# A graph layer with a mixture of experts: TensorE's chunk loop written out, ScalarE's loop of six chunks, and the carries in two scans

## Chip, cores and metric

The kernel runs on one core of one Trainium2 chip. The metric is the device time of one launch in microseconds (us), the median of the runs. TensorE is called PE in the profile, its weight loads PEld, VectorE is DVE, ScalarE is ACT, GpSimd is POOL, and SyncE, which only starts transfers here, is SP.

## What is computed

Two layers on 3750 nodes with 256 features and 60000 edges, sorted by target node:

```python
# layer 1: relational graph attention, R = 8 relations, H = 4 heads of 64
feat = einsum('ni,rhid->rnhd', layernorm(x), conv_weights)
e = leaky_relu(sum(feat[type, src] * attn_l[type]) + sum(feat[type, dst] * attn_r[type]), 0.2)
alpha = exp(e - segment_max(e, dst)) / segment_sum(exp(...), dst)
x = x + segment_sum(alpha * feat[type, src], dst) + h_bias
# layer 2: 8 experts, the 2 best of each node, 256 -> 256 -> 256
t = layernorm(x)
x = x + t + sum over experts of combine[:, e] * (gelu(t @ w1[e] + b1[e]) @ w2[e] + b2[e])
```

## The kernel before

**Two stages.** The first (up to about 340 us) computes all node rows for all relations (L515), stores them to HBM, and builds the tables of the edges. It is not touched. The second runs over the edges and the experts together.

**Slots, chunks, turns.** The edges lie in 528 slots of 128 edges, in order of their target. A chunk is 24 slots, so there are 22 chunks. A turn is 3 chunks (DEPTH), one for each of the buffers G_first, G_second and G_third, called b = 0, 1, 2. There are 7 turns, 0 to 6, and one last chunk. The targets are cut into 30 windows of 128 nodes. The sums of a window are what the experts need.

**What a chunk needs.** GpSimd gathers the 24 rows sets of a chunk from HBM, one indirect DMA a slot, in halves of 12 (L957, each half begins with a small index copy, L954). For each slot VectorE writes a one-hot matrix OH of the targets (`places`, L1382, four slots at a time). The rows are multiplied by their attention weights: the first 16 slots by VectorE (`weigh`, L1392, four slots at a time), the last 8 by ScalarE (L1259, 32 small activations). TensorE then adds each slot into the sums of its open window (`add_slot`, L1033). Where a window ends within the chunk (a bit of `fresh`), a branch closes the cell, and ScalarE copies it out (`copy_cell`, L1192).

**The weights of the next chunk** are made while the slots of this one are summed. It is a chain through three engines, whose TensorE links are four small steps, `turn_logits`, `turn_ends`, `turn_carries` and `turn_weights`:

1. `logits` (VectorE, L1323 and L1326), then `turn_logits` (TensorE, L1040) turns them.
2. `row_maxima` (VectorE, L1333 and L1334): a running maximum in each slot, forward and backward, then `turn_ends` (TensorE, L1046 and L1047) turns the ends of the slots into one row.
3. `carries` (VectorE, L1341 to L1356): a scan over the 24 slots for each head and direction, eight scans of 24 elements, carries the maxima from slot to slot. ScalarE's `rescale` takes an exponential (L1205), and `turn_carries` (TensorE, L1053 and L1056) turns the carries back.
4. `shifted` (VectorE, L1361 to L1374): the scans again with the carries, and the logits minus the maxima. ScalarE's `weights` takes the exponential (L1209), `turn_weights` (TensorE, L1062) turns it, and ScalarE copies it beside the gathered rows (L1211). Behind it VectorE can begin to `weigh` the next chunk.

**The order within a chunk** is written out by hand on each engine. TensorE has a step behind q = 2, 5, 8 and 11 of its twelve pairs of slots:

```python
if q % 3 == 2 and not last:
    steps[q // 3](c + 1)
```

That is behind slots 6, 12, 18 and the last. It also loads a register for the next chunk from memory behind q = 9 (`load_cells`). ScalarE copies the breaks and flags of the next chunk (`breaks`, L1199 and L1201, the flags are 4 x 24 values), weighs its 8 slots, and then copies cells, with `rescale` at q = 8 and `weights` at q = 11. VectorE does logits, places 2, weigh 3, places 3, row maxima, places 4 and 5, carries, shifted, then places 0 and 1 and weigh 0 of the next chunk, merges a window that crosses the chunks (L1530 to L1538), and weighs 1 and 2.

**Windows.** Behind each chunk with b = 0 or 1 a pair of windows goes through the experts (`window`: L1073 up, Gelu L1227, L1087 down, VectorE adds L1415). Behind b = 2 there is none, so the next turn's first chunk follows at once.

**The loops.** TensorE, ScalarE and GpSimd run a loop on the engine, `with eng.Fori(0, TURNS) as i`, with the 3 chunks of a turn as its body. So each of them jumps back between b = 2 and b = 0. VectorE's seven turns are written out, one behind the other.

## Time and profile before

| | |
|---|---|
| median of 3 runs | 1170.03 us (1167.75 to 1173.96) |
| the profiled execution | 1171.73 us |
| its span, first to last instruction | 1169.9 us |
| PE busy | 1019.7 us (87%) |
| DVE busy | 785.1 us (67%) |
| POOL busy | 597.0 us (51%) |
| ACT busy | 493.0 us (42%) |
| mean granted TensorE clock | 0.949 of full speed |

Busy shares are means over the span. PE's busy time has slow stretches in it, since the same matmul counts for more at a lower clock. The rest that lies between 340 us and the end is where this change works. A row of the timeline reads: start, length, engine, line, operation, count, and in brackets the idle time in front of it with what ended it. "issue" is idle time that no event in the profile explains.

### The profile page before, as it was taken

To read this page: it belongs to the slowest core of one execution; us is meant where nothing else is said; L and a number is where in the kernel's file an instruction comes from. 1 tells how busy PE (TensorE), PEld (TensorE's weight loads), DVE (VectorE), ACT (ScalarE), POOL (GpSimd) and SP (SyncE) were. 2 spreads that over 40 slices of the span, in tenths; PEclk is the share of its full clock that TensorE was granted. 3 is DMA by queue.
4 is the path that set the end of the run, shared out by engine and by line. 5 is a ranking of instruction groups with operands and counts; after the bars stand their busy time and mean duration, and the time that the engine had idled before them with its cause. 6 is when DMAs were issued, how large, how long until landed. Compare 5 with 4: busy or idle time off the path is not lost.

```text
span 1169.9 us, 20772 instructions
## 1 busy us (share of the span) xinstructions
PE 1019.7 (87%) x4654; PEld 749.9 (64%) x4655; DVE 785.1 (67%) x2139; ACT 493.0 (42%) x1472; POOL 597.0 (51%) x610
## 2 busy tenths in 40 slices
PE   7798999997024897999899899979998998999898
PEld 3355455553012685878687687858786886778687
DVE  6947499997057666676766776676767667765552
ACT  5355322222030554355553545443555536354532
POOL 1123000001678777777877677677758776750000
PEclk9999999999557898999999999989999998999999
DMA  8655667675393343344343334333433433380000
GB/s 282 181 175 198 199 219 260 237 265 179 96 259 102 98 117 101 100 112 124 84 119 101 95 94 116 109 93 98 116 90 86 123 96 94 93 99 4 12 10 7
DMA packets 74368, 147.52 MB, mean 126 GB/s; under 512 B 23258, under 2 KB 48000, under 8 KB 70896
## 3 DMA queue, kind: packets, MB, share of 16 engines
q0 software_dynamic: 25664, 71.30, 24.2%
q1 hardware_dynamic: 34127, 42.60, 11.4%
q10 hardware_dynamic: 14432, 31.95, 7.7%
q8 instruction: 59, 0.97, 0.4%
q14 instruction: 86, 0.70, 0.2%
HBM read 105.77 MB, written 40.05 MB: 125 GB/s over the span
## 4 chain that ended last, share of the span: by engine, by line
PE 63%; issue 4%; POOL 2%; DVE 2%; ACT 1%; DMA 0%; ACTq 0%; DVEq 0%; POOLq 0%
PE psh L1033 22%; PE ph L1073 18%; PE py L1087 18%; POOL G_second L957 2%; PE psW L1107 1%; PE psW L1123 1%; DVE G_first L1392 1%; PE psW L1116 1%; PE psS L1053 1%; ACT G_second L1259 1%; PE psW L1102 0%; PE psS L1040 0%; DMA G_second<-node_rows,ir 0%; ACT G_first L1211 0%; PE psS L1056 0%
## 5 line engine op out<-in xcount | busy, mean ns | idle before, releaser
L515 PE MATMUL psf<-wsb,xnT 128*128 128x512 f32 x480 | 233.3, 613 | 1.0 <-DMA wsb<-_L_gnn_conv_weights_dram 1.0
L1073 PE MATMUL ph<-hacc,w1s 128*128 (+1 forms) x960 | 228.2, 383 | 1.7 <-issue 1.7
L1087 PE MATMUL py<-w2s,hT 128*128 128x256 f32 x960 | 224.4, 379 | 0.0
L957 POOL DMA_INDIRECT G_third<-node_rows,ir x168 | 196.3, 1169 | 49.8 <-issue 48.4
L1415 DVE SCALAR_TENSOR_TENSOR xo<-py,comb,xo 128x256 f32 (+1 forms) x240 | 105.3, 479 | 166.3 <-PE py L1087 159.8
L1227 ACT ACTIVATE hT<-ph,b1s 128x256 f32<-128x256 f32 x240 | 100.2, 468 | 233.3 <-PE ph L1073 233.3
L1087 PEld LDWEIGHTS py<-w2s,hT 128*128 128x128 f32 x960 | 182.5, 190 | 24.7
L1073 PEld LDWEIGHTS ph<-hacc,w1s 128*128 128x128 f32 x960 | 176.8, 190 | 30.7 <-issue 9.0
L957 POOL DMA_INDIRECT G_second<-node_rows,ir x168 | 169.3, 1008 | 49.4 <-issue 47.1
L957 POOL DMA_INDIRECT G_first<-node_rows,ir x168 | 168.6, 1004 | 49.1 <-issue 45.4
L1033 PE MATMUL psh<-G_first,OH 128*128 128x260 f32 x384 | 112.8, 447 | 36.3 <-issue 29.2
L460 ACT COPY fsb<-psf 128x512 f32<-128x512 f32 x120 | 70.2, 585 | 147.1 <-PE psf L515 146.3
L515 PEld LDWEIGHTS psf<-wsb,xnT 128*128 128x128 f32 x480 | 84.0, 193 | 66.7 <-issue 64.7
L1033 PEld LDWEIGHTS psh<-G_first,OH 128*128 128x128 f32 x384 | 79.6, 220 | 62.5 <-issue 49.9
L378 POOL DMA_INDIRECT G_first<-node_rows,ir x24 | 22.7, 947 | 180.9 <-DMA node_rows<-fsb 173.9
L1033 PE MATMUL psh<-G_second,OH 128*128 128x260 f32 x336 | 86.8, 401 | 7.0 <-issue 6.2
L1033 PE MATMUL psh<-G_third,OH 128*128 128x260 f32 x336 | 83.8, 393 | 7.3 <-issue 6.8
L1382 DVE TENSOR_TENSOR OH<-iota_f,dloc 128x512 f32<-128x512 f32 x132 | 86.4, 681 | 0.0
L1033 PEld LDWEIGHTS psh<-G_second,OH 128*128 128x128 f32 x336 | 61.2, 194 | 25.7 <-issue 17.3
L1033 PEld LDWEIGHTS psh<-G_third,OH 128*128 128x128 f32 x336 | 60.0, 190 | 24.7 <-issue 17.1
L1259 ACT ACTIVATE G_first<-G_first 128x64 f32<-128x64 f32 x256 | 61.9, 332 | 1.8 <-DVE hacc L1538 1.8
L1040 PE MATMUL psS<-ident,elog 128*96 128x128 f32 x22 | 6.7, 304 | 55.6 <-DVE elog L1326 55.6
(249 smaller groups left out, 1242.7 us busy)
## 6 DMA issues: line engine op xcount, KB each, us to landing
node_rows<-fsb ACTq DMA_DIRECT2D x24, 1040.0 KB, 4.7
dlb<-slot_targets SPq DMA_DIRECT2D x33, 512.0 KB, 4.3
node_rows<-fsb ACTq DMA_DIRECT2D x5, 1024.0 KB, 6.5
residual_rows<-xt SPq DMA_DIRECT2D x5, 768.0 KB, 4.6
xin<-residual_rows SPq DMA_DIRECT2D x15, 256.0 KB, 3.6
out_dram<-xo SPq DMA_DIRECT2D x14, 256.0 KB
xt<-in_x_dram SPq DMA_DIRECT2D x4, 768.0 KB, 6.3
G_first<-node_rows,ir POOLq DMA_INDIRECT x192
```

What stands on the lines that cost most here:

```text
L378: eng.indirect_dma_start(G_first[:, j, :], None, feat_rows, bass.IndirectOffsetOnAxis(ap=ir2[:, j // HALF, j % HALF:j % HALF + 1], axis=0) ...
L460: eng.copy(fsb[:, b, 2 * c:2 * c + 2, 0:D], feature_bank(t, c)[:, :].rearrange("p (r d) -> p r d", r=2)).then_inc(s_fa, 1)
L515: mm = eng.matmul(feature_bank(t, c)[:, :], xnT[:, t % TR, k, :], wsb[:, k, 2 * c:2 * c + 2, :].rearrange("p r d -> p (r d)"), start=(k == ...
L957: eng.indirect_dma_start(G[q // 2][:, q % 2 * HALF + j, :], None, feat_rows, bass.IndirectOffsetOnAxis(ap=ir2[:, q, j:j + 1], axis=0))\
L1033: eng.matmul(bank_of(at), OH[:, j, :], G[b][:, j, :], start=first, stop=final)\
L1053: eng.matmul(psI[:, 2:2 + H], onesr[:, :], downe[:, :], start=True, stop=True)
L1073: mm = eng.matmul(ph[e % 2][:, hh * J * P:(hh + 1) * J * P] .rearrange("p (j n) -> p j n", j=J), w1s[:, k, e, hh * P:(hh + 1) * P], hacc[: ...
L1087: mm = eng.matmul(py[e % 2][:, j * D:(j + 1) * D], hT[:, e % 2, hh, j, :], w2s[:, hh, e, :], start=(hh == 0), stop=(hh == KD - 1))
L1227: eng.activation(hT[:, e % 2, hh, :, :].rearrange("p j n -> p (j n)"), ph[e % 2][:, hh * J * P:(hh + 1) * J * P], ACT.Gelu, bias=b1s[:, e, ...
L1259: ws = eng.activation(G[b][:, j, h * HD:(h + 1) * HD], G[b][:, j, h * HD:(h + 1) * HD], ACT.Copy, scale=G[b][:, j, D + h:D + h + 1])
L1382: eng.tensor_tensor(OH[:, 4 * q:4 * q + 4, :], iota_f[:, :].unsqueeze(1).to_broadcast([P, 4, P]), dloc[:, bass.ds(c * C + 4 * q, 4)].unsqu ...
L1415: eng.scalar_tensor_tensor(acc, py[e % 2][:, j * D:(j + 1) * D], comb[:, bass.ds(r * J + j, 1), e], acc, ALU.mult, ALU.add).then_inc(s_ya, 1)
```

## The change

TensorE's `Fori` over the turns becomes a Python loop, so that all 21 chunks stand one behind the other in its code. ScalarE's loop has three turns of six chunks, and the last turn stands behind it. The four TensorE steps go behind q = 2, 4, 7 and 10, that is slots 6, 10, 16 and 22, and ScalarE's two places follow them. On VectorE `row_maxima` goes ahead of places 3, and `carries` ahead of places 5. The eight scans of 24 elements become two of 100, over all heads, with a separating column of -BIG for each head, in PSUM (`psR`), in `flc` and in `begs`. The carry from chunk to chunk is copied into the separating column of `psR`. ScalarE's copy of the flags writes 4 x 4 x 24 values in place of 4 x 24.

```diff
-            flc = sb("flc", [1, 4, C], F32, c4)
+            flc = sb("flc", [1, 4, H, C + 1], F32, c4)
...
-            begs = sb("begs", [1, H, C + 1], F32, c4)
+            begs = sb("begs", [1, H * (C + 1) + 2], F32, c4)
...
-            psE, psR, psI, psX = psS[:, 0:P], psS[:, P:P + 2 * HC], psS[:, 320:326], psS[:, 328:328 + HC]
+            psE, psR, psI, psX = psS[:, 0:P], psS[0:1, P:P + 2 * (HC + H)], psS[:, 328:334], psS[:, 336:336 + HC]
+            psR = psR.rearrange("p (n h s) -> p n h s", n=2, h=H)
...
+            TURN_AT = (2, 4, 7, 10)
...
-                        eng.transpose(psR[0:1, 0:HC], fw[:, P - 1:P], ident[0:HC, 0:HC])
-                        eng.transpose(psR[0:1, HC:2 * HC], bw[:, 0:1], ident[0:HC, 0:HC]).then_inc(s_t2, 1)
+                        eng.transpose(psR[:, 0, :, 1:C + 1], fw[:, P - 1:P], ident[0:HC, 0:HC])
+                        eng.transpose(psR[:, 1, :, 1:C + 1], bw[:, 0:1], ident[0:HC, 0:HC]).then_inc(s_t2, 1)
...
-                            if q % 3 == 2 and not last:
-                                steps[q // 3](c + 1)
+                            if q in TURN_AT and not last:
+                                steps[TURN_AT.index(q)](c + 1)
...
-                    with eng.Fori(0, TURNS) as i:
+                    for i in range(TURNS):
                         for b in range(DEPTH):
                             chunk(i * DEPTH + b, b)
...
-                        eng.copy(flc[:, :, :], flag[:, :, bass.ds(c * C, C)]).then_inc(s_bf, 1)
+                        eng.copy(flc[:, :, :, 1:C + 1], flag[:, :, bass.ds(c * C, C)].unsqueeze(2)
+                                 .to_broadcast([1, 4, H, C])).then_inc(s_bf, 1)
...
-                            if q == 8:
+                            if q == TURN_AT[2]:
                                 rescale(c + 1)
-                            if q == 11:
+                            if q == TURN_AT[3]:
                                 weights(c + 1, (b + 1) % DEPTH)
...
-                    with eng.Fori(0, TURNS) as i:
-                        for b in range(DEPTH):
-                            chunk(i * DEPTH + b, b)
+                    with eng.Fori(0, TURNS // 2) as i:
+                        for b in range(2 * DEPTH):
+                            chunk(i * (2 * DEPTH) + b, b % DEPTH)
+                    for b in range(DEPTH):
+                        chunk((TURNS - 1) * DEPTH + b, b)
...
-                        for h in range(H):
-                            step(eng.tensor_tensor_scan(ends[:, h, 1:C + 1], flc[:, 1, :], psR[0:1, h * C:(h + 1) * C],
-                                                        ends[:, h, 0:1], ALU.add, ALU.max))
-                            step(eng.tensor_tensor_scan(begs[:, h, C - 1::-1], flc[:, 2, ::-1],
-                                                        psR[0:1, HC + h * C:HC + (h + 1) * C][:, ::-1], -BIG,
-                                                        ALU.add, ALU.max))
+                        step(eng.tensor_tensor_scan(flat(ends), flat(flc[:, 1, :, :]), flat(psR[:, 0, :, :]),
+                                                    -BIG, ALU.add, ALU.max))
+                        step(eng.tensor_tensor_scan(begs[:, HC + H - 1::-1], flat(flc[:, 2, :, :])[:, ::-1],
+                                                    flat(psR[:, 1, :, :])[:, ::-1], -BIG, ALU.add, ALU.max))
...
-                        eng.wait_ge(s_e3, c + 1)
-                        step(eng.tensor_copy(ends[:, :, 0:1], ends[:, :, C:C + 1]))
...
+                        step(eng.tensor_copy(psR[:, 0, :, 0], ends[:, :, C]))
...
                         weigh(c, b, 3)
-                        places(c, 3)
                         if not last:
                             row_maxima(*ahead)
+                        places(c, 3)
                         places(c, 4)
-                        places(c, 5)
                         info = eng.value_load(chunk_info[0:1, bass.ds(c, 1)], min_val=0, max_val=2 ** 15 - 1)
                         if not last:
                             carries(*ahead)
+                        places(c, 5)
+                        if not last:
                             shifted(*ahead)
```

## Rows read from the trace of the kernel before

**Rows 1.** The page: the chain that ended last, shares of the span

```profile
PE 63%; issue 4%; POOL 2%; DVE 2%; ACT 1%; DMA 0%; ACTq 0%; DVEq 0%; POOLq 0%
```

**Rows 2.** The waits: who waited for what, us in total, times, longest

```profile
PE psh L1033 <- issue: 42.3, 46, 3.7
...
ACT bkc L1199 <- issue: 24.4, 8, 3.9
```

**Rows 3.** Timeline of PE, turn 1 to 2, then turn 5 to 6

```profile
556.23 0.25 PE L1062 MATMUL psS<-ident,wrow 96*128 96x96 f32 x1
560.02 0.70 PE L1033 MATMUL psh<-G_first,OH 128*128 128x260 f32 x2 [3.54 <-issue]
...
574.72 0.25 PE L1062 MATMUL psS<-ident,wrow 96*128 96x96 f32 x1
...
983.64 0.25 PE L1062 MATMUL psS<-ident,wrow 96*128 96x96 f32 x1
...
1004.53 0.25 PE L1062 MATMUL psS<-ident,wrow 96*128 96x96 f32 x1
```

**Rows 4.** Timeline of DVE and ACT, the same change of turn

```profile
556.88 1.23 DVE L1392 TENSOR_TENSOR G_first<-G_first 128x1024 f32<-128x1024 f32 x1 [0.27 <-ACT G_first L1211]
...
560.89 0.30 ACT L1199 CAST bkc<-brkt 96x129 f32 x1 [3.71 <-issue]
...
561.26 7.74 ACT L1259 ACTIVATE G_first<-G_first 128x64 f32<-128x64 f32 x32
561.29 0.25 DVE L1323 TENSOR_TENSOR eraw<-G_second,er_all 128x96 f32<-128x96 f32 x1
```

**Rows 5.** Stretches: length, busy by engine, then clock, DMA share, GB/s

```profile
560.00:565.40 5.40, 5.21 (x15) 3.84 (x16) 4.14 (x7) 4.51 (x20) 4.49 (x4) 0.68 0.27 73
...
1092.50:1094.50 2.00, 0.00 (x1) 0.01 (x1) 1.64 (x4) 0.63 (x2) 0.00 (x0) 1.00 0.00 0
```

**Rows 6.** Timeline of PE at the last chunk, behind the loop's end

```profile
1094.50 0.70 PE L1033 MATMUL psh<-G_first,OH 128*128 128x260 f32 x2 [2.07 <-DVE G_first L1392]
```

**Rows 7.** Groups by line: busy us, mean ns, idle before

```profile
L1382 DVE TENSOR_TENSOR OH<-iota_f,dloc 128x512 f32<-128x512 f32 x132 | 86.4, 681 | 0.0
...
L1343 DVE TENSOR_TENSOR_SCAN begs<-flc,psS 1x24 f32<-1x24 f32 x88 | 14.7, 167 | 0.0
...
L1334 DVE TENSOR_TENSOR_SCAN bw<-bkc,psS 96x128 f32<-96x128 f32 x22 | 8.5, 388 | 0.0
...
L1201 ACT CAST flc<-flag 1x96 f32 (+1 forms) x22 | 5.8, 265 | 0.0
```

**Rows 8.** Timeline of ACT, DVE and PE, one chunk behind a window

```profile
605.50 7.74 ACT L1259 ACTIVATE G_second<-G_second 128x64 f32<-128x64 f32 x32
...
607.95 0.25 DVE L1323 TENSOR_TENSOR eraw<-G_third,er_all 128x96 f32<-128x96 f32 x1
...
614.57 0.30 ACT L1205 ACTIVATE downe<-down_m,zrow 1x4 f32<-1x4 f32 x1 [1.08 <-DVE down_m L1354]
...
615.71 0.16 DVE L1361 COPY inc<-psS 96x2 f32<-96x2 f32 x1 [0.88 <-PE psS L1056]
...
617.62 0.40 ACT L1209 ACTIVATE wrow<-wrow,zrow 96x128 f32<-96x128 f32 x1 [0.69 <-DVE wrow L1374]
...
618.06 1.58 PE L1033 MATMUL psh<-G_second,OH 128*128 128x260 f32 x6 [1.16 <-issue]
...
619.48 0.25 PE L1062 MATMUL psS<-ident,wrow 96*128 96x96 f32 x1
```

**Rows 9.** Timeline of POOL: two starts of a half, 12 halves apart

```profile
453.71 0.23 POOL L954 TENSOR_TENSOR ir<-el_idx,zero_i 128x12 int32<-128x12 int32 x1
...
656.95 0.21 POOL L954 TENSOR_TENSOR ir<-el_idx,zero_i 128x12 int32<-128x12 int32 x1 [4.97 <-PE psh L1033]
```

**Rows 10.** Timeline of DVE: logits on G_second in turns 1 and 6

```profile
456.67 0.26 DVE L1323 TENSOR_TENSOR eraw<-G_second,er_all 128x96 f32<-128x96 f32 x1 [5.15 <-DMA G_second<-node_rows,ir]
...
988.69 0.25 DVE L1323 TENSOR_TENSOR eraw<-G_second,er_all 128x96 f32<-128x96 f32 x1
```

More of the change, by code:

```diff
@@ L1015, in _ @@
                 def _(eng):
-                    eng.wait_ge(s_z, 2)
+                    eng.wait_ge(s_z, 3)
                     cell = eng.alloc_register("open_cell")
@@ L1178, in _ @@
                 def _(eng):
-                    eng.wait_ge(s_z, 2)
+                    eng.wait_ge(s_z, 3)
                     cell = eng.alloc_register("copied_cell")
@@ L1307, in _ @@
                     eng.reg_mov(done, 0)
-                    K = 15
-                    eng.memset(ends[:, :, 0:1], -BIG).then_inc(s_st3, 1)
-                    eng.memset(begs[:, :, C:C + 1], -BIG).then_inc(s_st3, 1)
-                    eng.wait_ge(s_z, 2)
+                    K = 9
+                    eng.memset(begs[:, :], -BIG)
+                    eng.memset(flc[:, :, :, :], -BIG).then_inc(s_z, 1)
+                    eng.memset(psR[:, :, :, :], -BIG).then_inc(s_st3, 2)
+                    eng.wait_ge(s_z, 3)
                     n = [0]
@@ L1317, in step, with flat @@
                         n[0] += 1
+                    def flat(a):
+                        return a.rearrange("p h s -> p (h s)")
                     def logits(c, b, i):
@@ L1346, in carries @@
-                        eng.wait_ge(s_st3, c * K + n[0] + 2)
-                        step(eng.tensor_tensor(down_m[:, :], ends[:, :, 0], begs[:, :, 0], ALU.max))
-                        step(eng.tensor_tensor(incr[:, 0, :, :], ends[:, :, 0:C],
-                                               flc[:, 0:1, :].to_broadcast([1, H, C]), ALU.add))
-                        step(eng.tensor_tensor(incr[:, 1, :, :], begs[:, :, 1:C + 1],
-                                               flc[:, 3:4, :].to_broadcast([1, H, C]), ALU.add))
@@ L1352, in carries @@
-                        eng.wait_ge(s_st3, c * K + n[0] + 2)
+                        step(eng.tensor_tensor_scan(flat(ends), flat(flc[:, 1, :, :]), flat(psR[:, 0, :, :]),
+                                                    -BIG, ALU.add, ALU.max))
+                        step(eng.tensor_tensor_scan(begs[:, HC + H - 1::-1], flat(flc[:, 2, :, :])[:, ::-1],
+                                                    flat(psR[:, 1, :, :])[:, ::-1], -BIG, ALU.add, ALU.max))
+                        eng.wait_ge(s_st3, c * K + n[0] + 2)
@@ new lines, in carries @@
+                        here, after = [begs[:, k:k + HC + H].rearrange("p (h s) -> p h s", h=H)[:, :, 0:C] for k in (1, 2)]
+                        step(eng.tensor_tensor(down_m[:, :], ends[:, :, 0], here[:, :, 0], ALU.max))
+                        step(eng.tensor_tensor(incr[:, 0, :, :], ends[:, :, 0:C], flc[:, 0, :, 1:C + 1], ALU.add))
+                        step(eng.tensor_tensor(incr[:, 1, :, :], after, flc[:, 3, :, 1:C + 1], ALU.add))
+                        step(eng.tensor_copy(psR[:, 0, :, 0], ends[:, :, C]))
@@ L1354, in carries @@
+                        eng.wait_ge(s_st3, c * K + n[0] + 1)
                         eng.tensor_tensor(down_m[:, :], ends[:, :, 0], down_m[:, :], ALU.subtract).then_inc(s_e3, 1)
-                        eng.wait_ge(s_e3, c + 1)
-                        step(eng.tensor_copy(ends[:, :, 0:1], ends[:, :, C:C + 1]))
                     def shifted(c, b, i):
```

## The prediction, made before the changed kernel was run

> **What bounds the kernel now.** I read the chain that ended last first: TensorE holds 63% of the span, and 4% is "issue", time that no event explains [rows 1]. The waits say where that is: TensorE stood 42.3 us in front of its slots in 46 places, and ScalarE 24.4 us in front of the first copy of a chunk, 8 times, 3.9 us at most [rows 2]. Then I read the timelines of a change of turn and of a chunk behind a window, the two kinds of stretch that the change touches. In the windows themselves TensorE goes without a gap, so they keep their length, and the change can only win between them.
>
> In a change of turn (b = 2 to b = 0) TensorE turns the weights at 556.23 and starts the next slot 3.54 us after it stopped, at 560.02 [rows 3]. VectorE had begun to weigh its rows at 556.88 and needed 1.23 us, so the slot was ready at 558.1 [rows 4]. ScalarE stood 3.71 us too, until 560.89 [rows 4]. Both jump back in their loops at this place. VectorE, whose turns are written out, goes through it without a stop. Behind the last turn, where TensorE falls out of its loop and does not jump back, it starts after 2.07 us, released by VectorE's weighing [rows 6]. So I take the 3.54 and 3.71 us as the price of the backward jump. The clock adds to it: in the first slots behind the jump the mean granted clock is 0.68, so part of the 5.4 us is at 1.2 GHz, while around the 2.07 us wait it stays at 2.4 [rows 5].
>
> The third thing to see is GpSimd, which gathers. From 453.71 to 651.98 (656.95 less the 4.97 it waited) it did 12 halves without waiting for anybody, which is 99.1 us a turn [rows 9]. VectorE waited for such a gather in turn 1 [rows 10]. TensorE's turn is (988.69 - 456.67) / 5 = 106.4 us [rows 10]. So GpSimd has only 7 us a turn in hand.
>
> **A chunk behind a window**, 12 of them in turns 1 to 6 (turn 0 waits for its gathers, and I count nothing there). The chain begins with logits at 607.95, and the carries are ready when ScalarE starts the rescale, 614.57 [rows 8].
> - Places 5 goes behind the carries: 0.68 us an instruction with some overlap [rows 7], 0.6 off the path. Its slots 20 to 23 come later than that. Row maxima ahead of places 3 only lets TensorE's `turn_ends` start sooner, behind slot 10.
> - The scans: 24 elements take 0.167, 128 take 0.388 [rows 7], so 100 are between these, 0.33 on the line through both. Two are 0.66. The eight are 1.34 by the shorter row, about 1.1 since each overlaps the next. The copy into `psR` now lies in front of the last subtraction, 0.1. Net 0.3 saved.
> - So the carries are ready at 613.7. But ScalarE ends its weighing at 605.50 + 7.74 = 613.24, and the flags copy is larger: 96 elements take 0.265 [rows 7] and 129 take 0.30 [rows 4], so 384 take 0.57, bounded by 0.265 and four times it. That is 0.3 more on ScalarE, and a cell copy of 0.35 often follows. It reaches the rescale at 613.9, 0.67 earlier than now.
> - From the rescale to `inc` it is 1.14 us now [rows 8], and a slot in front of TensorE's step is in it. With TensorE waiting for the step, 0.86. `inc` is at 614.8, 0.95 earlier.
> - From `inc` to the exponential 1.91, unchanged, then 0.40 [rows 8]: 617.1. Now TensorE turns the weights only at 619.48, because slots 21 to 23 and a 1.16 us gap (the register load) stand in front [rows 8]. With the step at q = 10, slots 17 to 20 (0.9), that gap and slots 21 and 22 (0.4) end at about 617.1 too. The turn is at 617.3, 2.2 earlier, and slot 23 behind it costs 0.2. **Gain 2.0 each, 24 in all.**
>
> What waits behind the new waits: TensorE stands up to 0.6 us at slot 10, 1.5 at slot 16 and some tenths at slot 22, and behind it the release of buffers to GpSimd, which has its halves in hand, and the cell copies.
>
> **A change of turn.** In turns 2 to 6 there are five, 18.5 us for the first and 20.9 for the last from one turning of weights to the next [rows 3], 96.3 in sum by the same view. New: slots start at 558.1. Logits stay at 561.29, since VectorE's order up to there has no idle in it [rows 4]. The carries are ready 5.75 later, 567.0. ScalarE starts when the merge is over, about 559.0, plus 0.6 for the copies, 7.74 and 0.35: 567.7. Rescale to turning, as above, 0.86 + 1.91 + 0.40 + 0.2: 571.1. That is 14.9 us, five times 74.5, a gain of 21.8. ScalarE still jumps back behind turns 1 and 3, where it ends at 561.26 + 0.3 + 7.74 + 0.35 = 569.65, 1.95 later: minus 3.9. **Net 17.9.** The change into turn 1 starts its chain at a gather that doesn't move (456.67, [rows 10]), and only its tail shortens: 2.2.
>
> The written-out code of TensorE shows nowhere in this trace. Its price lies between nothing, as on VectorE, and the whole 3.54 kept. I take nothing, from the row nearest to it, the end of the loop [rows 6].
>
> **The sum**: 24 + 17.9 + 2.2 = 44.1. Against GpSimd's pace: its gathers let the logits of turn 6 be at 456.67 + 5 x 99.1 = 952.2, 36.5 before 988.69, and of my sum 34.1 falls before that point (2.2, ten chunks, four changes of turn with both jumps). It fits, barely. As each hand-over in 19 chunks may cost a quarter us more than I draw it, I take off 5. Gain 39: 1171.7 becomes 1132.6 for the profiled execution, which is 1.7 over the median of the runs shown, so **1131**.
>
> **The rivals.**
> 1. *The moved turns bring nothing* (TensorE's waits at slots 10, 16 and 22 cost what they win, or the register load holds the path). Then only the jumps count: about 3.5 us a change less ScalarE's two, 20 in all, **1150**. For it: the 1.16 us gap stays in front of slot 21. Against it: TensorE turned the weights 1.5 us after they were ready. 0.17.
> 2. *GpSimd becomes the bound.* A gather takes longer where VectorE is dense, and more of it in less time could stretch its turn from 99.1 to 102. Then 22 remain up to turn 6 and some 9 behind it: **1140**. For it: only 7 us in hand, and VectorE waited in turn 1. Against it: in later turns it waited for TensorE, 4.97 [rows 9]. 0.13. The Trainium skill, "GPSIMD Engine Reference", in its table of the engine, says that its SBUF interfaces are shared with VectorE, with contention from instructions of two SBUF inputs. No row here separates that. By it the scans, which read PSUM, would take nothing from GpSimd.
> 3. *The code is fetched no faster written out*: 3.54 us stay in front of each first slot, and the clock falls as now. The slots and the turned logits come 3 us late, later steps catch up a part. 10 less: **1142**. 0.05.
> 4. *Slower: the clock falls in every chunk.* The new waits cut TensorE's slots in three, at about half the busy share of now, and the clock drops to 1.2 GHz and stays there into the window behind. In rows 5 a stretch of 5.4 us at 0.68 did the slots of some 3.5. A window that begins with 7 us at half speed loses 3.5, and 20 chunks lose 68: 1131 + 68 = **1199**. It decides from 2 us lost a chunk, 4 us at half clock. Against it: the clock held through 2.07 us of nothing [rows 5], and each new wait is shorter. 0.03. The Trainium skill, "TensorE: Matmul & The Clock Gate", section on what is actually happening, calls the throttled state the default which activity releases. [...] That the clock fell behind 3.54 us of idle agrees.
> 5. *No change*, if two of these meet: 0.02.
>
> My forecast has 0.60. **Range** 1119 to 1152: the low end is the whole sum with a little more, as constants take the place of register arithmetic in TensorE's waits, and GpSimd's cap of 36.5 + 15 allows no more. The high end takes in rivals 1 to 3. This leaves 2 in 10 outside at most. A change of 0.5%, 6 us, is what a measurement of this kernel can tell. Faster by more than that 0.95, within it 0.02, slower 0.03.
>
> **What would show it.** Right: TensorE idle near 2 us, released by VectorE, at each change of turn. ScalarE's 3.7 us wait twice in place of six times. The mean clock near 0.97. Two scans of 0.33. The weights turned 9.3 us behind the logits in a chunk behind a window, in place of 11.5 [rows 8]. The waits of VectorE for gathers near nothing, or a few us in turns 4 to 6. Wrong: idle "issue" over 3 us still at slot 0, half-clock stretches at the start of windows, VectorE waiting for G_second in each turn, or weights that are still turned over 11 us behind the logits.

## The result, and the profile after

The kernel after takes 1163.63 us, median of 14 runs (1159.64 to 1166.31). The kernel before took 1170.97 us, median of 14 runs on the same chip. The ratio is 0.9938, 95% interval 0.9924 to 0.9952: 7.3 us faster. The forecast was 1131 us, 39 us faster, with a range of 1119 to 1152. So the sign was right, and the size was wrong by a factor of five. The profiled execution took 1163.19 us, its span is 1161.4 us, 8.5 less than before, and the mean granted clock is 0.949, as before.

The chain that ended last has lost little. Its shares, from the page:

```profile
PE 60%; POOL 5%; issue 4%; ACT 1%; DVE 1%; DMA 0%; ACTq 0%; POOLq 0%
```

"issue" still has 4%, as in [rows 1]. The waits (who waited for what: us, times, longest) tell that these are other waits than before:

```profile
PE psh L1035 <- DVE G_first L1397: 14.5, 8, 3.1
...
PE psh L1035 <- issue: 13.3, 35, 1.2
POOL ir L956 <- PE psh L1035: 12.9, 4, 5.8
...
ACT bkc L1201 <- issue: 9.3, 4, 3.5
...
PE ph L1075 <- issue: 3.6, 1, 3.6
```

Against [rows 2] TensorE's "issue" in front of slots fell from 42.3 to 13.3 us and its longest from 3.7 to 1.2. In its place TensorE waits for VectorE's weighing. ScalarE's fell from 24.4 to 9.3. The last row is new: TensorE stood 3.6 us in front of a window's first product, once. GpSimd still waits for TensorE, 12.9 us, so it has time in hand.

The change from turn 1 to turn 2, timeline of PE, against [rows 3]:

```profile
556.01 0.25 PE L1064 MATMUL psS<-ident,wrow 96*128 96x96 f32 x1
...
558.32 0.70 PE L1035 MATMUL psh<-G_first,OH 128*128 128x260 f32 x2 [1.59 <-DVE G_first L1397]
...
569.51 0.70 PE L1035 MATMUL psh<-G_first,OH 128*128 128x260 f32 x2 [2.20 <-ACT hacc L1194]
```

The 3.54 us jump is gone, and the slot starts 1.59 us after TensorE stopped, released by VectorE. But eleven us later a slot waits 2.20 us for a cell copy of ScalarE, which is late. ScalarE at the same place, against [rows 4]:

```profile
560.67 0.30 ACT L1201 CAST bkc<-brkt 96x129 f32 x1 [3.34 <-issue]
560.87 0.51 ACT L1203 CAST flc<-flag 1x384 f32 x1
561.28 7.74 ACT L1262 ACTIVATE G_first<-G_first 128x64 f32<-128x64 f32 x32
```

A chunk behind a window, against [rows 8]: first VectorE and ScalarE, then TensorE.

```profile
608.10 0.25 DVE L1332 TENSOR_TENSOR eraw<-G_third,er_all 128x96 f32<-128x96 f32 x1
...
612.19 0.34 DVE L1349 TENSOR_TENSOR_SCAN ends<-flc,psS 1x100 f32<-1x100 f32 x1
612.46 0.32 DVE L1351 TENSOR_TENSOR_SCAN begs<-flc,psS 1x100 f32<-1x100 f32 x1
...
615.26 0.16 DVE L1366 COPY inc<-psS 96x2 f32<-96x2 f32 x1 [1.15 <-PE psS L1058]
```

```profile
613.83 0.29 ACT L1208 ACTIVATE downe<-down_m,zrow 1x4 f32<-1x4 f32 x1
...
617.35 0.40 ACT L1212 ACTIVATE wrow<-wrow,zrow 96x128 f32<-96x128 f32 x1
```

```profile
606.16 3.23 PE L1035 MATMUL psh<-G_second,OH 128*128 128x260 f32 x14
609.23 0.27 PE L1042 MATMUL psS<-ident,elog 128*96 128x128 f32 x1
609.52 2.12 PE L1035 MATMUL psh<-G_second,OH 128*128 128x260 f32 x8
611.48 0.25 PE L1048 MATMUL psS<-ident,fw 96*1 96x96 f32 x1
611.57 0.24 PE L1049 MATMUL psS<-ident,bw 96*1 96x96 f32 x1
611.86 2.95 PE L1035 MATMUL psh<-G_second,OH 128*128 128x260 f32 x12
614.75 0.38 PE L1055 MATMUL psS<-downe,onesr 1*128 1x4 f32 x2
614.99 0.23 PE L1058 MATMUL psS<-ident,incr 1*96 1x1 f32 x2
615.15 2.02 PE L1035 MATMUL psh<-G_second,OH 128*128 128x260 f32 x8
618.34 1.14 PE L1035 MATMUL psh<-G_second,OH 128*128 128x260 f32 x4 [1.17 <-issue]
619.32 0.25 PE L1064 MATMUL psS<-ident,wrow 96*128 96x96 f32 x1
...
619.87 1.46 PE L1075 MATMUL ph<-hacc,w1s 128*128 x6
```

Each x of a slot row is one instruction, and a slot is two (the x8 are slots 17 to 20). The exponential ends at 617.75, but TensorE turns the weights only at 619.32. Between the carries turned (614.99) and that it has 4 slots, the register load with its gap of 1.17 us, and 2 slots more. It never waits for the weights here. The gap in front of slot 21 is 1.17, where it was 1.16 before. But this chunk has the longest of them in both kernels. In the five chunks b = 1 of turns 2 to 6 it is 1.17, 0.40, 0.01, 0 and 0.06 us after, and it was 1.16, 0.67, 0.41, 0.71 and 0.85 before.

The end of the kernel, timeline of PE:

```profile
1080.04 11.35 PE L1035 MATMUL psh<-G_first,OH 128*128 128x260 f32 x48 [1.69 <-DVE G_first L1397]
1094.97 6.47 PE L1075 MATMUL ph<-hacc,w1s 128*128 x16 [3.57 <-issue]
```

Behind the last chunk TensorE stands 3.57 us, and its next 16 products take 6.47 us. The clock had fallen: the record of it shows 6.8 us at 1.2 GHz from 1093.7.

**Where the 8.5 us come from**, by the starts of the turned weights (one per chunk; turning to turning):

```
                                        before   after   difference
turn 0 and all ahead of it                                 -1.5
change into turn 1                       21.98   23.79     +1.8
five changes of turn, 2 to 6             96.3    85.1     -11.2
12 chunks behind a window, with it      527.6   524.0      -3.6
last turning to the end                  77.7    83.7      +6.0
```

The windows are 30.43 to 30.53 us each in both kernels.

### The profile page after: what moved, and what is told of

It is laid out like the page before. It is cut to its first block, busy times and chain, and to the rows that moved or that the text cites. A ratio compares the mean times of both kernels' runs of the same rounds, so it can differ in the third digit from the quotient of the medians.

```text
span 1161.4 us, 20458 instructions
## 1 busy us (share of the span) xinstructions
PE 1022.0 (88%) x4654; PEld 749.2 (65%) x4654; DVE 772.8 (67%) x2008; ACT 497.4 (43%) x1472; POOL 603.6 (52%) x610
## 3 DMA queue, kind: packets, MB, share of 16 engines
q8 instruction: 68, 1.11, 0.4%
## 4 chain that ended last, share of the span: by engine, by line
PE 60%; POOL 5%; issue 4%; ACT 1%; DVE 1%; DMA 0%; ACTq 0%; POOLq 0%
PE psh L1035 19%; PE ph L1075 19%; PE py L1089 18%; POOL G_second L959 3%; POOL G_third L959 2%; PE psW L1109 1%; ACT G_first L1262 1%; PE psW L1125 1%; PE psW L1118 1%; PE psS L1055 1%; DVE G_first L1397 0%; PE psW L1104 0%; DMA G_third<-node_rows,ir 0%; DMA G_second<-node_rows,ir 0%; PE psS L1042 0%
## 5 line engine op out<-in xcount | busy, mean ns | idle before, releaser
L959 POOL DMA_INDIRECT G_first<-node_rows,ir x168 | 176.0, 1047 | 49.1 <-issue 45.7
L1075 PEld LDWEIGHTS ph<-hacc,w1s 128*128 128x128 f32 x960 | 179.1, 192 | 33.9 <-issue 11.2
L378 POOL DMA_INDIRECT G_first<-node_rows,ir x24 | 22.7, 948 | 181.0 <-DMA node_rows<-fsb 174.0
L1035 PEld LDWEIGHTS psh<-G_first,OH 128*128 128x128 f32 x384 | 76.3, 214 | 49.1 <-issue 36.4
```

The source lines that it names most:

```text
L378: eng.indirect_dma_start(G_first[:, j, :], None, feat_rows, bass.IndirectOffsetOnAxis(ap=ir2[:, j // HALF, j % HALF:j % HALF + 1], axis=0) ...
L959: eng.indirect_dma_start(G[q // 2][:, q % 2 * HALF + j, :], None, feat_rows, bass.IndirectOffsetOnAxis(ap=ir2[:, q, j:j + 1], axis=0))\
L1035: eng.matmul(bank_of(at), OH[:, j, :], G[b][:, j, :], start=first, stop=final)\
L1075: mm = eng.matmul(ph[e % 2][:, hh * J * P:(hh + 1) * J * P] .rearrange("p (j n) -> p j n", j=J), w1s[:, k, e, hh * P:(hh + 1) * P], hacc[: ...
```

## Experiments

Each is built on the kernel after or the kernel before, and its ratio is to the kernel before on the same chip. The table gives the mean start of each step over the five chunks b = 1 of turns 2 to 6, in us from the chunk's first slot, read from the timelines. The columns are: logits, `rescale`, `inc`, the exponential of the weights, the weights turned, the window's first product.

```
                                   logits rescale   inc     exp   turned  window
before                              1.95    8.67    9.98   11.90   13.28   13.46
after                               1.99    7.67    9.35   11.32   12.57   13.24
e1  before, TensorE written out     1.96    8.64   10.00   11.92   13.12   13.49
e2  after, both loops back          1.89    7.64    9.26   11.23   12.64   13.19
e3  after, load early               1.94    7.67    9.35   11.35   12.08   13.13
e11 e1, load early                  1.95    8.67   10.01   11.94   12.52   13.41
e9  after, short scans              1.92    7.62    9.28   10.84   12.51   13.06
e10 e3, short scans                 1.89    7.63    9.26   10.83   11.99   12.63
e14 after, last step late           1.94    7.64    9.26   11.30   12.96   13.05
e7  e3, no jump at all              2.15    7.80    9.54   11.49   12.21   13.26
e12 e7, last step late              1.95    7.68    9.34   11.36   12.48   12.82
e13 e7, old order, eight scans      2.15    8.88   10.21   12.15   12.72   13.59
```

### The two halves of the change (e1, e2)

e1 is the kernel before with TensorE's loop written out and nothing else. e2 is the kernel after with both loops as before.

```diff
-                    with eng.Fori(0, TURNS) as i:
+                    for i in range(TURNS):
```

> The kernel before, with TensorE's loop alone written out. Theory A (TensorE's own work fills the chunks: a slot is two matmul instructions, 0.44 us, and not one): the change of turn loses TensorE's 3.5 us wait and its slow clock, about 2 us each in 6 places, but the slow entry into the last windows that the changed kernel shows (3.57 us of idle and half clock behind it) comes along, plus 6. Together 6 us faster than before, ratio 0.995. Theory B (the chain through VectorE and ScalarE sets the chunk): ScalarE's 3.7 us stay, so the changes of turn keep their length and only the loss at the end shows: 1.004.

> The changed kernel with both loops put back as before: only the moved turns, the moved places and the two scans are left. Theory A: TensorE is full in a chunk, so an earlier step gives nothing but what TensorE really stood idle, 0.3 us a chunk: ratio 0.994 to 1.0, and no slow entry at the end. Theory B (as the prediction had it): 2 us a chunk, 24 in all and some more at the changes of turn, ratio 0.977.

Measured: e1 0.9916 (0.9892 to 0.9939), span 1165.5. e2 0.9929 (0.9906 to 0.9952), span 1165.2. Against the span of before e1 gains 4.4 and e2 4.7 us. In e1 the changes of turn are 89.0 in place of 96.3, the one into turn 1 is 19.14 in place of 21.98, and the tail is 83.4 in place of 77.7. In e2 the changes are 92.5, the chunks behind windows 524.3, the tail 77.7. So the written-out code brings no stand at the changes of turn, the moved turns and scans are worth 3.3 us in 12 chunks, and the longer tail belongs to the written-out loop. e1's 0.995 lies just above its interval, and 1.004 is ruled out. In e2 Theory A's 0.994 fits, and Theory B's 0.977 does not. By the five changes and by the spans the halves add up. By the medians each half alone (8 to 10 us) does as well as both (7.3), and the intervals are too wide to settle that: a profile is one execution.

### The end of the written-out loop (e4)

`chunk(NC - 1, 0, True)` has behind its slots a conditional pair of windows, which the last chunk never takes. TensorE branches over that code. e4 leaves the pair out, on all engines.

```diff
-                        if b != DEPTH - 1:
+                        if b != DEPTH - 1 and not last:
```

> The changed kernel without the conditional pair of windows behind the last chunk on all three engines: the loop over the last windows does what is left, so the work is the same, but TensorE no longer jumps over the code of a pair of windows there. If the 3.57 us in front of the last but one pair is this forward jump, it goes, with the half clock behind it: 5 to 6 us, ratio to before 0.989. Rival: the wait belongs to the entry of the last loop, or to the code's place in memory: ratio 0.994 as the changed kernel.

Measured: 0.9865 (0.9839 to 0.989), tail 77.2 in place of 83.7. The rival's 0.994 is ruled out. The same place, timeline of PE in e4:

```profile
1082.61 11.35 PE L1035 MATMUL psh<-G_first,OH 128*128 128x260 f32 x48 [1.69 <-DVE G_first L1397]
1093.80 3.62 PE L1075 MATMUL ph<-hacc,w1s 128*128 x16
```

No stand, and 16 products in 3.62 us in place of 6.47. So this forward skip cost about 6.6 us, 3.6 of standing and 2.9 of low clock, nearly as much as the whole change gained. The trace also has the branches themselves, as TensorE's sequencer ran them (shortest, median and longest in ns). First the branch around a pair of windows, in the kernel before and after, then the branch at the end of TensorE's loop in the kernel before:

```profile
L933 PEldq COMPARE_BRANCH  x15: 86/86/611, 367.2 to 1104.9; - x15
L935 PEldq COMPARE_BRANCH  x15: 86/89/3711, 366.4 to 1090.5; - x15
L1170 PEldq COMPARE_BRANCH  x7: 76/3687/3855, 445.4 to 1091.4; - x7
```

Fourteen times the pair runs and the branch takes 0.09 us. The longest is the last one, over the pair's code. It takes 3.45 to 3.93 us in all ten kernels with TensorE's loop written out and the pair in place. TensorE then stands 2.07 to 3.59 us, less in e5, e10 and e14, where the 48 products ahead ran partly at the low clock and covered more of it. Where TensorE keeps its loop the same branch takes 0.61 us (before) and 0.46 (e2), and in e4, e7, e12 and e13 it is gone.

### ScalarE's two remaining jumps (e5)

```diff
-                    with eng.Fori(0, TURNS // 2) as i:
-                        for b in range(2 * DEPTH):
-                            chunk(i * (2 * DEPTH) + b, b % DEPTH)
-                    for b in range(DEPTH):
-                        chunk((TURNS - 1) * DEPTH + b, b)
+                    for i in range(TURNS):
+                        for b in range(DEPTH):
+                            chunk(i * DEPTH + b, b)
```

> The changed kernel with all seven turns of ScalarE written out, so its two remaining jumps back go too. The changes of turn with ScalarE's jump took 19.2 and 17.8 us from one turning of weights to the next, those without 15.9 to 16.4. If the jump makes the difference, both fall to 16 and 5 us come off: ratio to before 0.990. Rival: the gathers or the clock make them long, and they stay: 0.994.

Measured: 0.9875 (0.9847 to 0.9903), changes of turn 80.6 in place of 85.1: 4.5 us for two jumps. ScalarE in the change from turn 1 to 2:

```profile
560.61 0.30 ACT L1201 CAST bkc<-brkt 96x129 f32<-96x129 bf16 x1 [1.47 <-DVE hacc L1542]
560.81 0.51 ACT L1203 CAST flc<-flag 1x384 f32<-1x384 bf16 x1
```

It now waits for VectorE's merge, an event, in place of 3.34 us of "issue". The execution is 1.8 us later at this point, so the starts can't be compared as they stand. From ScalarE's copy of the turned weights (556.30 in the kernel after, 558.11 in e5) to the copy of the breaks it is 4.37 and 2.50 us. The change of turn takes 16.32 in place of 19.17.

### What holds a chunk behind a window (e3, e11, e9, e10)

e3 takes the register load from between slots 20 and 21 to the chunk's first slot, in the kernel after. e11 does the same in e1, with the old order.

```diff
                         fresh = now >> 5
+                        if not last:
+                            load_cells(c + 1)
...
-                            if q == 9 and not last:
-                                load_cells(c + 1)
```

> The changed kernel with TensorE's register load for the next chunk at the top of the chunk, where TensorE's sequencer is ahead of it (behind a window) or waits anyway (change of turn), in place of behind slot 20. Theory A: the gap of 1.17 us in front of slot 21 is this load, and TensorE is the bound, so about 1 us comes off each of 20 chunks: ratio to before 0.977. Rival 1: the load costs TensorE the same wherever it stands: 0.994, the gap now at slot 0. Rival 2 (theory B): the gap goes but the turned weights come no earlier: 0.992.

> The kernel before with TensorE's loop written out and the early register load: old places of the steps, eight scans. With TensorE's loop alone written out the ratio was 0.992. If TensorE's own time sets the chunk, the load's 1.17 us come off here too, and no slot stands behind the last step: singles fall from 13.5 to 12.8 us, ratio 0.981, as good as the changed kernel with the same edit (0.986) or better, so that the moved steps and the two scans are worth nothing. If the moved steps are worth what the changed kernel's chain gained (0.6 us up to the exponential), the singles stay at 13.3 or more, ratio 0.989.

Measured: e3 0.9863 (0.9839 to 0.9887), e11 0.9944 (0.992 to 0.9969). None of the ratios that were expected for the two came. The profiled execution of e3 (1153.59 us) is the fastest of its five, whose median is 1157.66, so its span of 1151.8 flatters it. e3's chunk, timeline of PE:

```profile
609.98 2.02 PE L1035 MATMUL psh<-G_second,OH 128*128 128x260 f32 x8
612.22 1.14 PE L1035 MATMUL psh<-G_second,OH 128*128 128x260 f32 x4 [0.23 <-issue]
613.20 0.25 PE L1064 MATMUL psS<-ident,wrow 96*128 96x96 f32 x1
613.28 0.63 PE L1035 MATMUL psh<-G_second,OH 128*128 128x260 f32 x2
613.90 3.71 PE L1075 MATMUL ph<-hacc,w1s 128*128 x16
```

The gap is 0.23 in place of 1.17, and none in the four other chunks b = 1. The weights are turned 0.5 us earlier, as the table has it, but the window only 0.1. With the old order (e11 against e1) the window moves by 0.08. So where a window follows, removing the load's gap alone brings a tenth of a us. e3's gain lies elsewhere: behind b = 2, where no window follows, the next chunk starts 0.44 us earlier (14.42 us from the chunk's first slot, in place of 14.86). By the turned weights its span is shorter by 2.5 us in the 12 chunks, 2.7 in the five changes of turn, 3.2 ahead of them and 1.2 behind the last turning.

e9 and e10 shorten the chain and leave the rest. The two scans of `shifted` run over 8 columns in place of 128, so the maxima of the other columns are not carried. e9 does that in the kernel after, e10 in e3.

```diff
-                        eng.tensor_tensor_scan(fw[:, :], bkc[:, 0:P], psE[0:HC, :], inc[:, 0:1],
+                        eng.tensor_tensor_scan(fw[:, 0:8], bkc[:, 0:8], psE[0:HC, 0:8], inc[:, 0:1],
```

> The changed kernel with the two scans behind the carries cut from 128 to 8 columns (the weights come out wrong for it, the rest of the work is the same). In the changed kernel the weights are turned 3.3 us behind inc in a chunk behind a window. Theory A (TensorE's order sets this stretch: slots 17 to 20 at 0.44 us, the register load, slots 21 and 22): the exponential comes 0.6 us earlier and the turning does not, still 3.2 to 3.3 behind inc, and the chunk keeps 13.2 us. Theory B (the chain sets it): the turning comes 0.6 earlier and the chunk is 12.6 us.

> The same short scans where the register load stands at the top of the chunk. There the turning came 2.7 us behind inc and 0.7 behind the exponential. Theory A with its order mended: slots 17 to 22 need 2.7 us by themselves, so at most 0.2 us is won, 12.9 us a chunk behind a window. Theory B: 0.6 us, 12.5.

Measured: e9 0.9929 (0.9903 to 0.9955), the same as the kernel after within the intervals. e10 0.9816 (0.9763 to 0.9869). In e9 the exponential starts 0.48 earlier, the weights are turned 0.06 earlier and the window starts 0.18 earlier. In e10, against e3, the same 0.5 at the exponential brings the window from 13.13 to 12.63, close to Theory B's 12.5, though the weights are turned only 0.09 earlier. So there are two nearly equal paths. TensorE's own order sets the turning in both: 12.51 with the load in place (e9), 11.99 with it away (e10), so the load costs 0.5 us a chunk and not its longest gap. The chain sets the window once the load is away. Turn 3 shows how, first ScalarE and TensorE in e3, then in e10:

```profile
713.95 0.40 ACT L1212 ACTIVATE wrow<-wrow,zrow 96x128 f32<-96x128 f32 x1 [3.22 <-DVE wrow L1379]
711.86 2.90 PE L1035 MATMUL psh<-G_second,OH 128*128 128x260 f32 x12
714.60 0.25 PE L1064 MATMUL psS<-ident,wrow 96*128 96x96 f32 x1
714.68 0.70 PE L1035 MATMUL psh<-G_second,OH 128*128 128x260 f32 x2
715.74 3.71 PE L1075 MATMUL ph<-hacc,w1s 128*128 x16 [0.36 <-issue]
```

```profile
713.92 0.40 ACT L1212 ACTIVATE wrow<-wrow,zrow 96x128 f32<-96x128 f32 x1 [2.65 <-DVE wrow L1379]
712.39 2.90 PE L1035 MATMUL psh<-G_second,OH 128*128 128x260 f32 x12
715.12 0.25 PE L1064 MATMUL psS<-ident,wrow 96*128 96x96 f32 x1
...
715.70 3.72 PE L1075 MATMUL ph<-hacc,w1s 128*128 x16
```

In both the weights are turned straight behind slot 22, so TensorE's array does not wait for them. But its sequencer, which also has to work out addresses and branches, does wait for the exponential: its next instruction starts 0.05 us behind the exponential's end in both, and slot 23's addresses and the window's branches come behind it. From the exponential's end to the window's first product it is 1.32 to 1.43 us in all ten such chunks of e3 and e10, and 1.02 to 1.11 in e11 and e12, where slot 23 stands ahead of the step. In the kernel after it is 1.32 to 1.46, and 2.12 in the chunk of turn 2 with its gap of 1.17. So in four of its five chunks the exponential and the way of the sequencer behind it may well set the window already, with the load close behind: taking either away alone brings 0.1 to 0.2 us.

### Slot 23 behind the last step (e14, e12)

```diff
-            TURN_AT = (2, 4, 7, 10)
+            TURN_AT = (2, 4, 7, 11)
```

> The kernel after with its last step behind slot 23 as in the kernel before (steps behind slots 6, 10, 16 and 23), all else as after. Theory A (slot 23 behind the last step costs its own 0.44 us, since the weights come to be turned on TensorE's own order anyway): turned weights 0.1 to 0.4 us later, window start 0.2 to 0.4 us earlier in each chunk, 17 chunks, ratio 0.988 to 0.991. Rival B (the weights are what the step waits for, so a slot behind them or ahead of them costs the same): ratio 0.994, window start 13.2 to 13.3 us.

> The combination of all three edits (ratio 0.980) with the last step put back behind the last slot, q = 11 in place of 10. The weights are turned about 0.6 us later or at the same time, and the slot that stood behind the step is gone from the path. If TensorE's sum of work is the bound, both come out equal within 0.2%: 0.980. If the chain is the bound and the slot behind the step is a loss, as the early load suggests (the turning 0.7 us behind the exponential, the window 1.05 behind the turning), it is faster by 0.3 us a chunk: 0.975.

Measured: e14 0.9926 (0.9907 to 0.9944), e12 0.9818 (0.9783 to 0.9853). In e14 the weights come 0.4 later and the window 0.19 earlier, but the five changes of turn are 89.0 in place of 85.1. There the weighing of the next rows waits for the turned weights and TensorE for it, so slot 23 behind the step costs nothing, and ahead of it, it makes the turning later: from the turned weights to the next turn's first slot it is 2.3 us in both kernels (TensorE stands 2.06 to 2.16 of it in place of 1.59 to 1.69). Together nothing that can be measured. The window moved as Theory A said, and the time did not follow it: of its 0.988 to 0.991 only the upper end touches the interval. In e12 against e7 the window comes 0.44 earlier, 0.3 of it behind the exponential, the changes are 80.4 in place of 77.3, and the times are equal within the intervals, as the 0.980 had it and not the 0.975. So slot 23 behind the step costs 0.2 to 0.4 us where a window follows, and at a change of turn the place behind the step is the better one.

### Fewer columns in the slots (e6, e8)

Both cut the products of slots that neither open nor close a cell to 32 columns by 64, so that their share of the sums is left out. e6 is the kernel after, e8 is e1.

```diff
+                        if first or final:
+                            mm = eng.matmul(bank_of(at), OH[:, j, :], G[b][:, j, :], start=first, stop=final)
+                        else:
+                            mm = eng.matmul(psh[0:32, bass.ds((at & 1) * 512, 64)], OH[:, j, 0:32], G[b][:, j, 0:64],
+                                            start=False, stop=False)
```

> The changed kernel with light matmuls: every slot that neither opens nor closes a cell multiplies 32 columns of the one-hot matrix by 64 of the 260 columns, so the sums of the windows lack the rest. TensorE's time for a slot falls from 0.44 us to about 0.2. Theory A (TensorE's slots set a chunk behind a window, 13.3 us): it falls to the length of the chain through VectorE and ScalarE, 11.5 by the prediction, while the windows keep their 30.4. Theory B (the chain sets it already): 13.3 stays.

> The same light matmuls in the kernel before, with TensorE's loop written out: the old places of the four steps, eight scans. It leaves out the same part of the sums. If the moved steps and the two scans are worth 1 us or more a chunk once TensorE has room (they shorten the chain), a chunk behind a window is 1 us or more longer here than in the kernel with the new order. If they are worth nothing in themselves, both are equal within 0.3 us.

Measured: e6 1.0093 (1.0062 to 1.0123), e8 1.0109 (1.0085 to 1.0133): less work, and slower than the kernel before. Stretches (length, busy by engine PE, PEld, DVE, ACT, POOL, then clock, DMA share, GB/s), of the kernel after and of e6:

```profile
700.00:800.00 100.00, 94.58 (x437) 76.96 (x436) 69.27 (x205) 50.55 (x161) 75.85 (x77) 0.98 0.39 105
```

```profile
700.00:800.00 100.00, 87.67 (x422) 67.49 (x422) 65.75 (x195) 50.26 (x159) 73.49 (x72) 0.80 0.37 101
```

The clock is 0.80 in place of 0.98. Its record has 264 us at 1.2 GHz behind 400 us, against 32 in the kernel after, and the low stretches reach into the windows: they take 31.4 to 32.8 us in place of 30.5. The window behind the chunk of e6 that answers to the one above begins so:

```profile
624.66 4.65 PE L1080 MATMUL ph<-hacc,w1s 128*128 x16
```

4.65 us for what took 3.62 to 3.71 elsewhere. So these runs can't say what bounds a chunk, since the clock moved with the work, and both orders end at the same 13.35 us. They show the second half of rival 4, a low clock that starts in the chunks and reaches into the windows. That short waits alone bring it, its first half, no run shows. The Trainium skill, "TensorE: Matmul & The Clock Gate", section on what is actually happening, says that the throttled state is the default and that activity releases it. The runs agree so far as less work for TensorE came with the lower clock, 0.838 and 0.845 against 0.949. Whether the columns or the idle time between slots did it (TensorE is busy 87.67 us of the stretch, in place of 94.58) they can't say.

### All of it together (e7, e13)

e7 is the kernel after with e3, e4 and e5 in one. e13 is the same on the kernel before: all jumps away and the load early, but the old places and the eight scans.

> The changed kernel with the early register load, ScalarE written out, and no conditional pair of windows behind the last chunk. If the three gains are independent: 1163.6 less 6 (load, ratio 0.986 against 0.994), less 6 (end), less 5 (ScalarE) is 1147 us, ratio to before 0.979. If two of them are the same thing (the early load won mostly by fewer slow stretches of the clock, which the others also bring), 0.983.

> The kernel before with both engines' loops written out, the register loads ahead of the cell's products, and no conditional pair of windows after the last chunk: e7 without its moved turns and without the two scans. Theory A (the slots' time and the chain's time nearly coincide, and the moved turns and the scans are worth about 0.6 us a chunk once the loads are out of the way): the window starts 13.41 us after the chunk's first slot (as in e11) against 12.82 to 13.26, the changes of turn stay near 15.0 less ScalarE's jump, the ratio to the kernel before is about 0.986. Rival B (the moved turns and scans bring nothing in that combination either): ratio 0.980, as e7 and e12.

Measured: e7 0.9798 (0.9772 to 0.9823), 1147.93 us, as three independent gains would have it (0.979). e13 0.988 (0.9855 to 0.9904), 1156.55 us. e7 beats both kernels, and so does e12. The difference of e13 to e7 is 0.8%, some 9 us. In the traces it is 530.4 against 522.7 in the 12 chunks and 79.9 against 77.3 in the changes. So the moved turns and the scans are worth 0.64 us a chunk where nothing else is in the way (the window behind b = 1 comes 0.33 earlier in the table, the rest lies in the other chunks), against 0.3 in the kernel after. Theory A's 0.6 holds for the price, and Rival B's 0.980 is ruled out, though Theory A's own ratio of 0.986 is just inside the interval and its window at 13.41 came at 13.59.

## Why the prediction was wrong

**The step that failed** is "slots 17 to 20 (0.9), that gap and slots 21 and 22 (0.4) end at about 617.1 too". I priced a slot at 0.22 us. That is the pitch of one matmul instruction, and a slot is two of them: slots 17 to 20 took x8 in 2.02 us, so 0.44 to 0.5 a slot. [Rows 8] had it already, x6 in 1.58 us for slots 21 to 23, and the 0.25 us of the step starts 1.42 after them. With 2.2 + 1.2 + 1.0 us behind the carries turned at about 615.0, TensorE reaches the turning at 619.3, and not at 617.1. I followed the chain's time only and never added up TensorE's own. From the first slot to the turned weights it has 46 instructions at 0.219 us (x14 from 606.16 to 609.23), 10.1 us, the load's gap of 1.2, and three steps, 0.29, 0.38 and 0.40 by the starts in that timeline: 12.4, and this chunk took 13.2, since the next product behind each of these also starts a little later. The forecast turned the weights at 617.3, 11.3 us behind the first slot at 605.97. That left the steps no time at all. In the mean of the five chunks the gap is 0.33 us, and the weights are turned at 12.57. e9 shows that this is TensorE's own time: with the exponential 0.5 us earlier it is still 12.51. The 1.16 of [rows 8], which I took for every chunk, was the longest of its five (mean 0.76).

The same step put the time behind the exponential at almost nothing: its end at 617.1, the turning at 617.3, slot 23 for 0.2, so that the window would start 0.4 us behind the exponential's end. It starts 1.32 to 1.46 behind it in four chunks and 2.12 in the fifth. In e10, with load and chain both shortened, it is still 1.32 to 1.43. The mean was 1.15 in the kernel before, and it is 1.52 now. So of the 0.58 us that the exponential moved, 0.22 arrives at the window, where 2.0 were forecast.

**Term by term.** The 12 chunks: 24 forecast, 3.6 measured. The changes of turn, jumps deducted: 17.9 forecast, 11.2 measured. Without a jump of ScalarE they are 15.85, 16.42 and 15.87, in place of 14.9, with one 19.17 and 17.76, in place of 16.85. The same slot price is in these, as the weights turn 1.7 us behind the exponential's start there (12.95 and 14.69 from the first slot in the mean), where 0.6 was forecast. The change into turn 1: 2.2 forecast, 1.8 lost. The tail: nothing forecast, 6.0 lost. In turn 0 and ahead of it 1.5 was gained that I hadn't counted. The sum of 44.1, before the 5 taken off, less 20.4, 6.7, 4.0 and 6.0, plus 1.5, is 8.5, as in the span.

**What was right.** The chain up to the exponential moved about as priced: `rescale` 1.0 earlier (forecast 0.67), `inc` 0.63 and the exponential 0.58 (0.95 for both). The scans are 0.34 and 0.32 (0.33), the flags' copy 0.50 (0.57). ScalarE's jumps are two: 9.3 us of "issue", less the 1.9 that e5 keeps, is 3.7 each, and each costs the change 2.2 (1.95). The written-out code cost no stand within a turn: the waits of TensorE at the changes are 1.59 to 1.69 us, released by VectorE. GpSimd was no bound: it waited 12.9 us for TensorE.

**The signs that I named.** Weights turned 9.3 us behind the logits: they came 10.6 behind (12.57 less 1.99), before it was 11.3. A clock near 0.97: 0.949. The first told of the failed step at once.

**The rivals.** Rival 1 came nearest. Its mechanism (the register load holds the path) is half of what e3, e9 and e10 show, but it gave 1150 since it took 20 for the jumps. By the profile e1 won 10.0 ahead of its tail, 4.4 in all. Rivals 2 and 3 did not come. Rival 4 did not in this kernel, and e6 shows its low clock with lighter slots. No rival had the branch over the last chunk's pair of windows, in the call right behind the loop that the diff changes: while the loop was a loop, `chunk(NC - 1, 0, True)` behind it skipped the same code, in 77.7 us of tail. I had read [rows 6] as "no jump, no price".

**The forward skip.** The Trainium skill, "Runtime: NRT & Kernel Launch", section "Instruction fetch mechanics", says that instructions are fetched ahead in order, and that a taken branch to code outside the part that is held waits for a fetch. The trace agrees: TensorE stands 3.16 to 3.74 us behind its backward jumps in the kernel before, 3.57 at the forward skip in the kernel after, none at the places where e1 runs straight on. But no event in the profile shows a fetch, and the same skip took 0.61 us in the kernel before and 0.46 in e2. Why, with the same code behind the loop, no run here tells: e4 takes the branch and the code out together.

**Open.** The change into turn 1 is 1.8 us longer than before, 4.6 longer than in e1. Its logits wait for a gather, at 456.52 in the kernel after as at 456.67 before [rows 10], and TensorE stands behind them, as this row shows:

```profile
457.19 0.45 PE L1042 MATMUL psS<-ident,elog 128*96 128x128 f32 x1 [4.48 <-DVE elog L1335]
```

In e1 that wait is 0.86. There TensorE comes to the step 1.4 us later (454.1, here 452.7) and the logits start at 454.28, since the gather lands 2.2 us sooner. The clock was low for 3.4 us there, and in the kernel after for 10.2 us in two stretches from 448.6, as in the kernel before (10.2 from 449.1). Why the gather lands later no run took apart. Nor is it settled why e1 and e2 don't add up in their medians.

## What to carry to other kernels

Before a step is moved forward on an engine, add up that engine's own instructions in the stretch, in instructions and not in the program's words (one call can be two), with register loads and steps: that floor caps the gain of every shorter chain. Read such a load's price from several chunks, since one can show the longest. Where the engine's sequencer waits for an event, count what it still has to do behind the wait, here 1.0 to 1.4 us. Where two paths are nearly equal, each repair alone is worth little, and only both together show it (window behind b = 1: e3 0.1, e9 0.2, e10 0.6 us earlier). When a loop is written out, look for every branch that is left, the forward ones too, and give the code behind a condition that can't come true no place.

## What the runs showed that I had not expected

- The skip over the last pair's code cost about as much as a backward jump: the branch took 3.45 to 3.93 us in ten kernels, and the loop's own jump before had 3.69 in the median. With the low clock behind it, taking it away saved 6.6 us (e4).
- Cutting the columns of most slots from 260 to 64 made the kernel 1.5% slower than the one it was cut from (1.0093 against 0.9938), and the granted clock fell from 0.949 to 0.838.
- An event that TensorE's array never waited for still set the window's start, through the sequencer: 1.32 to 1.43 us from the exponential's end to the first product in e3 and e10, though the weights were turned at nearly the same time in both (12.08 and 11.99).
- One register load between two slots leaves TensorE idle in front of slot 21 for anything from 0 to 1.17 us, and costs 0.5 us in the mean (e9 against e10). Ahead of the chunk's first slot (e3) no gap shows behind a window, and at most 0.23 is left at slot 21 of the chunks b = 1.
